# A decoder layer's attention output: 16-bit halves multiplied as the DMA turned them, instead of 32-bit halves made from them

**Profile.** How to read it: one execution, slowest core, us unless ns; L and a number is a source line. 1 busy time by engine, 2 the same in 40 slices (tenths; PEclk the granted TensorE clock), 3 DMA queues, 4 the chain that set the end, 5 groups by cost and what they waited for, 6 DMA issues and landing times.

```text
span 2050.5 us, 27875 instructions
## 1 busy us (share of the span) xinstructions
PE 1934.1 (94%) x8336; PEld 1556.2 (76%) x8336; DVE 1410.3 (69%) x2475; ACT 756.1 (37%) x1503; POOL 759.0 (37%) x823
## 2 busy tenths in 40 slices
PE   5999889989999879778999999999999999999999
PEld 4777767767777657566788888888888888888887
DVE  5999989997999869889655444554555554555443
ACT  3666546663666546445221111221112112121211
POOL 4787558874787548666011011111001100110000
PEclk9999999999999999989999999999999999999999
DMA  7666456652766446775012111111112111121102
GB/s 182 142 132 135 78 108 135 137 118 57 143 133 133 98 87 134 116 116 108 29 54 58 35 49 51 54 41 49 48 46 61 38 46 48 51 59 34 49 23 82
DMA packets 432035, 169.02 MB, mean 82 GB/s; under 512 B 353896, under 2 KB 406888, under 8 KB 431976
## 3 DMA queue, kind: packets, MB, share of 16 engines
q1 hardware_dynamic: 431976, 168.37, 37.4%
HBM read 79.44 MB, written 4.98 MB: 41 GB/s over the span
## 4 chain that ended last, share of the span: by engine, by line
PE 51%; DVE 0%; issue 0%; ACT 0%
PE bank L183 17%; PE bank L184 17%; PE bank L185 17%; PE bank L377 0%; DVE x L1467 0%; DVE inter_lo L1460 0%; DVE act_buf L1453 0%; ACT inter_hi L1406 0%
## 5 line engine op out<-in xcount | busy, mean ns | idle before, releaser
L353 POOL TENSOR_TENSOR dq_w<-dq_turned,scale_cols 128x512 f32<-128x512 f16 x90 | 105.8, 1176 | 858.3 <-DMA dq_turned<-dq_codes 815.3
L663 POOL TENSOR_TENSOR pT_lo<-turned,scale_col 128x512 fp32r<-128x512 f16 x272 | 306.0, 1126 | 77.6 <-DMA turned<-prob 73.4
L1110 DVE SCALAR_TENSOR_TENSOR prob<-prob,rinv 128x512 f16<-128x512 f32 x272 | 269.6, 991 | 9.7
L1396 ACT ACTIVATE act_buf<-bank 128x512 f32<-128x512 f32 x128 | 76.5, 598 | 497.5 <-PE bank L185 497.5
L969 ACT ACTIVATE pT_hi<-turned 128x512 fp32r<-128x512 f16 x272 | 171.3, 631 | 213.2 <-DMA turned<-prob 212.3
L959 ACT ACTIVATE prob<-bank,neg_max 128x512 f32<-128x512 f32 x272 | 185.6, 682 | 142.6 <-DVE neg_max L1116 142.3
L1453 DVE TENSOR_TENSOR act_buf<-act_buf,bank 128x512 f32<-128x512 f32 x128 | 87.9, 687 | 216.9 <-PE bank L185 216.9
L1107 DVE TENSOR_SCALAR prob<-prob,rinv 128x512 f16<-128x512 f32 x272 | 197.3, 725 | 44.6 <-DMA turned<-prob 24.6
L653 POOL TENSOR_TENSOR rsum<-rsum,scale_col 128x1 f32<-128x1 f32 x272 | 139.5, 513 | 166.1 <-ACT prob L959 166.1
L183 PE MATMUL bank<-wd_hi,inter_hi 128*128 128x512 f32 x512 | 199.4, 390 | 0.7 <-DVE x L1467 0.7
L1406 ACT ACTIVATE inter_hi<-act_buf 128x512 fp32r<-128x512 f32 x128 | 80.9, 632 | 322.1 <-DVE act_buf L1453 322.1
(11 more groups left out here) (157 smaller groups left out, 4380.5 us busy)
## 6 DMA issues: line engine op xcount, KB each, us to landing
scale_cols<-scales_T SPq DMA_DIRECT2D x96, 256.0 KB
wq_st<-in_L_attn_Wq_dram SPq DMA_DIRECT2D x64, 256.0 KB, 3.2
wo_st<-in_L_attn_Wo_dram SPq DMA_DIRECT2D x64, 256.0 KB, 3.0
turned<-prob SPq DMA_TRANSPOSE x272, 3.1
x<-in_x_dram SPq DMA_DIRECT2D x4, 1024.0 KB, 8.3
packed<-L_ffn_gate_W_packed_dram SPq DMA_DIRECT2D x16, 256.0 KB, 3.0
packed<-n_L_ffn_up_W_packed_dram SPq DMA_DIRECT2D x16, 256.0 KB, 3.1
packed<-L_ffn_down_W_packed_dram SPq DMA_DIRECT2D x16, 256.0 KB, 4.1
```

Of the source, the lines that this page charges most:

```text
L353: pool.tensor_tensor(dq[2][n % 2], dq[1][n % 2], scale_cols[:, n % 3, :], ALU.mult).then_inc(dq_weight, 1)
L663: pool.tensor_tensor(pT[p][1][:, :, j * P:(j + 1) * P], turned16[:, j, NT:2 * NT, :], scale_col[:].unsqueeze(2).to_broadcast((P, NT, P)), ...
L1110: dve.scalar_tensor_tensor(out=prob16[:, j % 2, 1, :], in0=prob[:, j % 2, :], scalar=rinv[:, p, j:j + 1], in1=prob16[:, j % 2, 0, :], op0= ...
```

**Starting point.**

| what | before |
|---|---|
| time, median of 3 runs (lowest to highest) | 2057.23 us (2051.67 to 2060.26) |
| the profiled execution: time, span | 2052.3 us, 2050.5 us |
| busy share of the span: PE, DVE, ACT, POOL | 94%, 69%, 37%, 37% |
| GpSimd copies the low half (`turned_lo`), x272 | 306.0 us, 1126 ns each |
| GpSimd scales the sums (`scale_sum`), x272 | 139.5 us, 513 ns each |
| ScalarE copies the high half (`turned_hi`), x272 | 171.3 us, 631 ns each |
| VectorE writes the high float16 half, x272 | 197.3 us, 725 ns each |
| VectorE writes the low float16 half, x272 | 269.6 us, 991 ns each |
| VectorE row maximum, x272 | 184.6 us, 679 ns each |

**Computes.**

```python
x = x + attention(layernorm(x), Wq, bq, Wk, bk, Wv, bv, Wo, bo)   # 16 query heads, one key and value head
x = x + cross(layernorm(x), ctx, Wq, bq, Wk, bk)
x = x + ffn(layernorm(x), gate, up, down)                         # 4-bit weights, 512 -> 4096 -> 512

def attention(x, ...):          # x: 4 batches x 512 tokens x 512
    q = (x @ Wq + bq).reshape(B, S, 16, 128)
    k, v = x @ Wk + bk, x @ Wv + bv                                # 128 wide, shared by the heads
    attn = softmax(einsum('bnhd,bmd->bnhm', q, k) / sqrt(128))
    return einsum('bnhm,bmd->bnhd', attn, v).reshape(B, S, 2048) @ Wo + bo

def cross(h, ctx, ...):
    attention = softmax(einsum('bnd,bmd->bnm', ctx @ Wq.T + bq, ctx @ Wk.T + bk))
    return einsum('bln,bmn->blm', h, attention)
```

**Change tried.** The value rows are scaled by a power of two for each of their 128 rows, split into float16 halves by VectorE, and turned by one DMA per batch into `v16`; the 32-bit pair `v`, its transposes on TensorE and its copies are gone. The float16 halves of the probabilities are multiplied as the DMA left them, in `turned16`, which now has two buffers for two heads; `pT` and both copies (`turned_hi`, `turned_lo`) are gone. VectorE inverts the sum and multiplies it by 16384 itself, and GpSimd's `scale_sum` is gone. The powers of two are taken out where the output of a head leaves PSUM (`v_back`), and where the cross product is added. The second layer norm's output `l2T` becomes a float16 pair too, scaled by 2048.

```diff
@@ VectorE @@
-    dve.wait_ge(rsum_scaled, START + tiles_before(b, h, j + 1))
-    dve.reciprocal(rinv[:, p, j:j + 1], rsum14[:, p, j:j + 1]).then_inc(rsum_inv, 1)
+    def values_scale(b):                      # once a batch, in first_heads at j == 0
+        n = b * 4
+        dve.wait_ge(item_pre, START + b * 2 + 2)
+        dve.tensor_reduce(v_max[:], vf, AX.X, ALU.max)
+        dve.tensor_reduce(v_min[:], vf, AX.X, ALU.min, negate=True).then_inc(v_prepared, 1)
+        dve.wait_ge(v_prepared, n + 1)
+        dve.tensor_scalar(v_max[:], v_max[:], v_min[:], SMALLEST, ALU.max, ALU.max).then_inc(v_prepared, 1)
...
+    def values_split(b):                      # once a batch, in first_heads at j == 1
...
+        dve.tensor_scalar(v_rows[:, 0, :], vf, v_factor[:], None, ALU.mult).then_inc(v_hi16_made, 1)
+        dve.wait_ge(v_hi16_made, b + 1)
+        dve.scalar_tensor_tensor(out=v_rows[:, 1, :], in0=vf, scalar=v_factor[:], in1=v_rows[:, 0, :],
+                                 op0=ALU.mult, op1=ALU.subtract).then_inc(v_split, 1)
+    def inverse_sum(b, h, p, j):              # ahead of minus_max of the next tile
+        dve.wait_ge(exp_made, START + tiles_before(b, h, j + 1))
+        dve.reciprocal(rinv[:, p, j:j + 1], rsum[:, p, j:j + 1]).then_inc(rsum_inv, 1)
+        dve.wait_ge(rsum_inv, tiles_before(b, h, j + 1))
+        dve.tensor_scalar(rinv14[:, p, j:j + 1], rinv[:, p, j:j + 1], P_SCALE, None, ALU.mult)\
+           .then_inc(rinv_scaled, 1)
+    def split(b, h, p, j):                    # behind minus_max, where normalise stood
+        dve.wait_ge(rinv_scaled, tiles_before(b, h, j + 1))
...
-    dve.tensor_scalar(prob16[:, j % 2, 0, :], prob[:, j % 2, :], rinv[:, p, j:j + 1], None,
+    dve.tensor_scalar(prob16[:, j % 2, 0, :], prob[:, j % 2, :], rinv14[:, p, j:j + 1], None,
                       ALU.mult).then_inc(p_hi16_made, 1)
@@ GpSimd @@
-    def scale_sum(b, h, p, j):
-        pool.wait_ge(exp_made, START + tiles_before(b, h, j + 1))
-        pool.tensor_tensor(rsum14[:, p, j:j + 1], rsum[:, p, j:j + 1], scale_col[:], ALU.mult)\
-            .then_inc(rsum_scaled, 1)
-    def turned_lo(b, h, p, j):
...
-        pool.tensor_tensor(pT[p][1][:, :, j * P:(j + 1) * P], turned16[:, j, NT:2 * NT, :],
-                           scale_col[:].unsqueeze(2).to_broadcast((P, NT, P)), ALU.mult)\
-            .then_inc(pt_lo_made, 1)
@@ ScalarE @@
-    def turned_hi(b, h, p, j):
...
-        act.activation(pT[p][0][:, :, j * P:(j + 1) * P], turned16[:, j, 0:NT, :], ACT.Copy,
-                       scale=1.0 / P_SCALE).then_inc(pt_hi_made, 1)
@@ DMA queue @@
-    if n >= NT:
-        sp.wait_ge(pt_hi_made, START + n - NT + 1)
-        sp.wait_ge(pt_lo_made, START + n - NT + 1)
-    sp.dma_start_transpose(turned16[:, j], prob16[:, j % 2].rearrange("p a n -> p (a n)"))\
+    sp.wait_ge(pv_mm, last_use(b, H, h))
+    if h < 2:
+        sp.wait_ge(xm_mm, START + b * NT)
+    sp.dma_start_transpose(turned16[:, h % 2, j], prob16[:, j % 2].rearrange("p a n -> p (a n)"))\
...
+    if i == 1 and j == NT - 1:
+        sp.wait_ge(v_split, b + 1)
+        sp.wait_ge(pv_mm, START + b * H)
+        sp.dma_start_transpose(v16[:].rearrange("p a c d -> p (a c) d"),
+                               v_rows[:].rearrange("p a n -> p (a n)")).then_inc(v_turned, 16)
@@ TensorE @@
-    pe.wait_ge(pt_hi_made, START + tiles_before(b, h, NT))
-    pe.wait_ge(pt_lo_made, START + tiles_before(b, h, NT))
+    for t in range(NT):
+        pe.wait_ge(p_turned[t], turn_count(b, h))
...
-    mm = mm3(pe, ps_pv[:], (v[0][:, c, :], v[1][:, c, :]),
-             (pT[p][0][:, c, :], pT[p][1][:, c, :]), c == 0, c == NT - 1)
+    mm = mm3(pe, ps_pv[:], (v16[:, 0, c, :], v16[:, 1, c, :]),
+             turned_probabilities(p, c), c == 0, c == NT - 1)
```

More of the change, by code:

```diff
@@ L46, in decoder_layer @@
     XH = H
-    LN1, CTX, KEY, VALT, XQ, XK, VAL = 0, 4, 6, 7, 8, 9, 10
-    ITEMS = 11
+    LN1, CTX, KEY, VALT, XQ, XK = 0, 4, 6, 7, 8, 9
+    ITEMS = 10
     SPLITS = ITEMS - 1
@@ L145, in decoder_layer @@
         exp_made = sem("exp_made")
-        rsum_scaled = sem("rsum_scaled")
         rsum_inv = sem("rsum_inv")
+        rinv_scaled = sem("rinv_scaled")
         p_hi16_made = sem("p_hi16_made")
+        v_prepared = sem("v_prepared")
+        v_hi16_made = sem("v_hi16_made")
+        v_split = sem("v_split")
+        v_turned = sem("v_turned")
         p_split = sem("p_split")
         p_turned = [sem(f"p_turned{n}") for n in range(4)]
-        pt_hi_made = sem("pt_hi_made")
-        pt_lo_made = sem("pt_lo_made")
         pv_mm = sem("pv_mm")
@@ L194, in decoder_layer @@
                        w_lo_made, v_made, in_lo_made, h_ready)
-        pool_started = (wq_lo_made, wo_lo_made, dq_weight, pt_lo_made, rsum_scaled, *p_turned)
+        pool_started = (wq_lo_made, wo_lo_made, dq_weight, *p_turned)
         def start(engine, sems):
@@ L410, in decoder_layer @@
             kT = pair("kT", [P, S])
-            v = pair("v", [P, NT, HD])
+            v_rows = sb("v_rows", [P, 2, S], F16)
+            v16 = sb("v16", [P, 2, NT, HD], F16)
+            v_max = sb("v_max", [P, 1])
+            v_min = sb("v_min", [P, 1])
+            v_factor = sb("v_factor", [P, 1])
+            v_back = sb("v_back", [P, 1])
             wkv_p = wg0
@@ L434, in decoder_layer @@
             prob16 = sb("prob16", [P, 2, 2, S], F16)
[L435 to L439, removed]
+            turned16 = sb("turned16", [P, 2, NT, 2 * NT, P], F16)
+            wkv = turned16[:, 0, 0:2].rearrange("p a c d -> p a (c d)").bitcast(F32)\
+                                     .rearrange("p a (c d) -> p a c d", c=KC)
+            xw = turned16[:, 0, 2].rearrange("p c d -> p (c d)").bitcast(F32).rearrange("p (a c) -> p a c", a=2)
             neg_max = sb("neg_max", [P, 2, NT])
             rsum = sb("rsum", [P, 2, NT])
-            rsum14 = sb("rsum14", [P, 2, NT])
             rinv = sb("rinv", [P, 2, NT])
-            pT = [pair(f"pT{n}", [P, NT, S]) for n in range(2)]
+            rinv14 = sb("rinv14", [P, 2, NT])
             at = [pair(f"at{n}", [P, S]) for n in range(2)]
-            l2T = pT[(H - 1) % 2]
-            xpT = pT[XH % 2]
+            l2T = sb("l2T_hi", [P, KC, S], F16), sb("l2T_lo", [P, KC, S], F16)
             wq_dram = wq_in.rearrange("(c p) (h d) -> p c h d", p=P, d=HD)
@@ L470, in decoder_layer @@
                        (H + 2, 2): KEY}
-            ITEMS_AFTER = (VALT, XQ, XK, VAL)
-            ITEM_BANK = [ps_q] * 4 + [ps_s[0], ps_s[1], ps_q, ps_q, ps_s[0], ps_s[1], ps_pv]
-            P_SCALE = 16384.0
+            ITEMS_AFTER = (VALT, XQ, XK)
+            ITEM_BANK = [ps_q] * 4 + [ps_s[0], ps_s[1], ps_q, ps_q, ps_s[0], ps_s[1]]
+            P_SCALE, H_SCALE = 16384.0, 2048.0
+            EXPONENT, ONE = 0x7F800000, 1 << 23
+            SMALLEST = 2.0 ** -90
             HALVES = (0, 1), (2, 3)
@@ L486, in turn_count, with turned_probabilities @@
                 return START + (b * (H + 1) + h + 1) * 16
[L488 to L493, removed]
+            def turned_probabilities(p, c):
+                return turned16[:, p, :, c, :], turned16[:, p, :, NT + c, :]
             def item_at(i, j):
@@ L619, in batch @@
                         load_codes(sp, 0)
+                    iteration(b, 1, more)
                     if more:
-                        sp.wait_ge(item_lo, split_count(b, VAL))
+                        sp.wait_ge(item_lo, split_count(b, XK))
+                        sp.wait_ge(v_split, b + 1)
                         sp.dma_start(ctx_sb[:], ctx_dram[b + 1]).then_inc(ctx_loaded, 16)
-                    iteration(b, 1, more)
                     for i in range(2, LAST + 1):
@@ L640, in _ @@
                 pool.memset(zero_col[:], 0.0).then_inc(const_made, 1)
-                pool.memset(scale_col[:], 1.0 / P_SCALE).then_inc(const_made, 1)
-                pool.wait_ge(const_made, 5)
+                pool.wait_ge(const_made, 4)
                 def add_bo(b, t):
@@ L670, in iteration @@
                     for j in range(NT):
[L671 to L674, removed]
                         if j == 0 and (at_work(i, -1, H) or (more and i == H - 1)):
@@ L686, in iteration @@
                                 .then_inc(wo_lo_made, 1)
-                        if not (isinstance(i, int) and i < 2):
-                            for h, p_h, t in turned_tiles(i, par, j):
-                                turned_lo(b, h, p_h, t)
                         if j == 1 and more and isinstance(i, int) and i == H - 1:
@@ L753, in item @@
                                      (hT[0][:, c, :], hT[1][:, c, :]), c == 0, c == KC - 1)
[L754 to L758, removed]
                     else:
@@ L792, in cross_product @@
                     if t == 0:
-                        pe.wait_ge(pt_hi_made, START + tiles_before(b, XH, NT))
-                        pe.wait_ge(pt_lo_made, START + tiles_before(b, XH, NT))
+                        for j in range(NT):
```

(82 more changed lines are left out.)

13 lines of the change are left out of this document (1 added, 12 removed).

**Effect.** The edit saved 3.0% of the run time.

The changed kernel takes 1994.82 us (median of 4 runs, 1992.69 to 1998.19), the kernel before 2056.2 us beside it: a ratio of 0.9704, 95% interval 0.9678 to 0.9729, or some 61 us.

A forecast was written before the change was run, and what follows sets the result against it. TensorE was taken to bound the kernel inside a batch, VectorE where the pipeline fills. About 18 us from 64 heads, 20 from filling and 5 from the last batch gave 2057 - 43 = 2014 us, 1980 to 2046 in 8 of 10.

The forecast's parts named there:

- the net term: Filling heads, each tile: VectorE gets back up to 0.65 us against one more small operation (reciprocal 0.15 us); 0.4 us net.
- Inside a batch TensorE sets the pace.: Steady heads: 48 matmuls 0.23 us apart take 11.0 of 11.5 us; removing waits gives at most 0.5 us per head.
- 16-bit operands: Matmuls inside a batch: at best 0.213 us instead of 0.23, over 12 of 48 matmuls 0.2 us per head.
- Filling, 20 us.: Where the pipeline fills, VectorE limits: 3 us from shorter writes, 2 from waits and clock, 5 us for each of four batches.
- The last batch, 5 us.: Last batch, where VectorE and GpSimd also prepare weights: may give 5 us more.
- The values' work: Values' reductions and split on VectorE: about 4 us a batch, but beside the cross product where TensorE is full; counted as nothing.
- the way to slower: VectorE's longer order on the chain from scores to next bank: 4 us a batch without relief, about 2075 us; slower 0.07.

**Why the prediction was right in its range and wrong in where the time was.**

The main cause of the gain is that GpSimd no longer copies the low half of every probability tile: those 272 copies of 1.1 us stretched VectorE's two writes of the halves, and in the kernel before VectorE's work set the time of a steady head. Three runs show it. With the copies taken from GpSimd alone and given to ScalarE in the kernel before, all else as it was, the time fell by 42 us (ratio 0.9792, 0.9775 to 0.9809). With GpSimd's copies and its scaling of the sums put back into the changed kernel, the copies read by nobody, it was back at 2055.28 us, 1.0013 of the kernel before (1.0003 to 1.0022). The same kernel without the copies took 1987.04 us (0.9683, 0.9667 to 0.9699): 68 us for copies that no engine reads and only the DMA queue waits for, two heads later. How the 61 us split is not shown in full: 42 us go with the copies where ScalarE has to make them instead, all else together is worth nothing while GpSimd copies (1.0013), and no single run assigns the 18 us or so between 0.9792 and 0.9704. In the profiled executions the move of the copies to ScalarE alone gave 45.8 us where the whole change gave 56.0: 4.2 of 6.4 us in the filling stretches, 11.0 of 14.7 in the steady heads, 13.5 where the change gave 10.8 from one batch to the next, and 17.0 of 23.9 in the last batch.

**What one copy does to VectorE.** The prediction said that the low half takes 1.41 us beside GpSimd's copy and 0.75 us without, that up to 0.65 us a tile come back, and that 0.4 us are left net of one small operation more. The pair of times was right, the net term was not: over all tiles the low half's mean fell from 991 to 765 ns and the high half's from 725 to 675 ns, 0.28 us together, and the small operation took 0.15 us. What was not seen is that GpSimd's other work does the same. In the changed kernel the weights' low halves still run on GpSimd, and a write of the high half beside one takes 0.97 us, alone 0.48 us (timeline, GpSimd and VectorE):

```profile
346.20 1.29 POOL L666 TENSOR_TENSOR wq_lo<-wq_st,wq_hi 128x512 fp32r<-128x512 f32 x1 [4.21 <-ACT wq_hi L949]
...
346.81 0.97 DVE L1103 TENSOR_SCALAR prob<-prob,rinv 128x512 f16<-128x512 f32 x1
...
350.05 0.48 DVE L1103 TENSOR_SCALAR prob<-prob,rinv 128x512 f16<-128x512 f32 x1
```

The write starts at 346.81, GpSimd ends at 347.49, and VectorE ends 0.29 us behind it, at 347.78: it seems to have been held until GpSimd was done, and some 0.2 us of its 0.48 us, an estimate from these rows, to have passed meanwhile. The Trainium skill says in "SBUF — State Buffer", section "Who interferes with whom", that VectorE's second pair of SBUF ports is GpSimd's only one, and that a VectorE instruction which needs it, for a two-port mode or for a second SBUF input beside a GpSimd instruction that reads SBUF, is blocked for the whole of a GpSimd instruction that started first. The trace agrees for the low half, which has two inputs in SBUF and took 1.41 us in place of 0.75 us; the high half has one, and its 0.97 us agree if it runs in a two-port mode, which no row shows. The same section of the Trainium skill says that a VectorE instruction with at most one SBUF input and no two-port mode does not contend with GpSimd. The trace agrees with this: the row maximum, read from PSUM, took 0.68 us before and 0.69 us after.

**"Inside a batch TensorE sets the pace."** This step failed for the kernel before. Its reckoning, 48 matmuls of 0.23 us in a head of 11.5 us, left 0.5 us, which the prediction took for TensorE's waits; together with the 16-bit operands it credited 0.3 us a head (for 64 heads that is 19 us; the 18 us of its sum are a slip). The gap was VectorE's doing. Four steady heads of the kernel before:

```profile
354.00:400.00 46.00, 45.41 (x192) 35.74 (x192) 44.07 (x73) 30.14 (x64) 37.05 (x41) 1.00 0.67 136
```

and of the changed one:

```profile
344.36:388.43 44.07, 44.07 (x195) 30.89 (x193) 42.27 (x89) 21.25 (x48) 10.34 (x8) 1.00 0.68 143
```

The columns are the window, its length, and the busy us of PE (TensorE), PEld (its weight loads), DVE (VectorE), ACT and POOL, so VectorE's is the third: 44.07 / 4 = 11.02 us a head of 11.50 before, 42.27 / 4 = 10.57 of 11.02 after. With GpSimd's copies put back into the changed kernel, read by nobody, it was 11.87 of 12.32, and with its scaling of the sums put back too, 11.08 of 11.56. In the three kernels in which GpSimd copies, the head is VectorE's busy time and 0.45 to 0.48 us. In the changed kernel that sum fits this window only. In its first batch VectorE has less work, 10.31 us a head, and the head is no shorter:

```profile
101.71:145.69 43.98, 43.98 (x194) 31.15 (x193) 41.23 (x89) 21.70 (x49) 10.24 (x8) 1.00 0.69 145
```

TensorE fills both windows of the changed kernel (44.07 of 44.07 and 43.98 of 43.98 us, against 45.41 of 46.00 before), and with the sums on GpSimd and no copies 9.70 us of VectorE work gave heads of 11.00 us again. VectorE's 9.70, 10.31 and 10.57 us make no difference, so 11.0 us is TensorE's own pace: VectorE held the heads above it in the kernel before, and the change took VectorE out of the way down to that floor. In the ten steady heads of three batches it gained 14.7 us, 0.49 us a head where 0.3 us were forecast, and for another reason.

**16-bit operands.** Forecast were 0.213 us a matmul and at best 0.2 us a head. The pace was met, 0.21 to 0.22 us; the steady head got 0.1 us (11.00 us with 16-bit operands and the sums on GpSimd, 11.09 us in the kernel before with the low copies on ScalarE, both with VectorE at 10.1 us or less). With the changed kernel's matmuls of probabilities times values put back on 32-bit operands a steady head took 11.13 us in place of 11.02, and the kernel 1994.35 us (ratio 0.9722, 0.9706 to 0.9738, beside 0.9704): nothing clear of noise.

**Filling, 20 us.** This term was mis-sized: the four filling stretches gained 6.4 us together, and the first batch's was 2.7 us slower, 36.1 us in place of 33.4. The relief was there, but VectorE's work in such a stretch (the third busy time) did not fall. The second batch's, before:

```profile
256.80:297.70 40.90, 34.30 (x134) 26.22 (x133) 33.01 (x59) 17.21 (x38) 20.25 (x28) 0.92 0.48 102
```

after:

```profile
250.01:289.20 39.19, 33.57 (x136) 20.30 (x134) 33.38 (x78) 12.55 (x29) 6.90 (x8) 0.96 0.52 114
```

The second small operation and the values' work fill what the shorter writes freed. The first batch's loss goes in part with the clock: the granted clock over that stretch was 0.81, and 0.90 before. With the probabilities times values on 32-bit operands, and VectorE's order as in the changed kernel, the stretch took 34.2 us at 0.90. With the sums scaled by GpSimd as before it took 33.1 us, also at 0.90, so the inversion that VectorE now does ahead of the next row maximum may cost the rest; no run tried that order by itself.

**The last batch, 5 us.** Mis-sized the other way: from head 3 to the last matmul of the cross product it gained 23.9 us. In the six heads that prepare weights (scores of head 8 to scores of head 14) VectorE lost 13.3 us of work and the stretch 13.3 us. Before:

```profile
828.84:930.20 101.36, 80.22 (x289) 60.41 (x288) 83.78 (x135) 48.27 (x102) 63.76 (x67) 0.88 0.74 114
```

after:

```profile
795.70:883.77 88.07, 75.30 (x290) 48.34 (x289) 70.45 (x159) 35.66 (x78) 22.42 (x18) 0.92 0.83 133
```

VectorE's integer steps on the weight codes gave 8.5 us of the 13.3 us. One set of them before, with what GpSimd did beside it:

```profile
835.55 1.67 POOL L353 TENSOR_TENSOR hn<-hn,scale_cols 128x512 f32<-128x512 f16 x1
837.18 1.08 POOL L663 TENSOR_TENSOR pT_lo<-turned,scale_col 128x512 fp32r<-128x512 f16 x1
...
836.11 1.26 DVE L308 TENSOR_SCALAR code_bits<-packed 128x256 int32<-128x256 int32 x1
837.40 1.14 DVE L316 SCALAR_TENSOR_TENSOR code_bits<-code_bits 128x256 int32<-128x256 int32 x1
838.58 0.29 DVE L319 TENSOR_SCALAR code_bits<-code_bits 128x256 int32<-128x256 int32 x1
```

In the changed kernel the three take 0.28, 0.43 and 0.29 us. The second stood beside a copy (3.6 us in all five sets), the first beside GpSimd's multiplication of the weights by their scales (4.9 us), which the change left in and which only no longer meets them. Nor does work fall into time one for one here: with the low copies on ScalarE in the kernel before, VectorE lost 12.7 us in these six heads and the stretch 8.4 us. The change of batch, for which nothing was forecast beyond the filling, gave another 10.8 us over three batches; with the low copies on ScalarE alone it gave 13.5 us, so the copies on GpSimd account for this too.

**The values' work and the way to slower.** Four microseconds a batch were said to lie beside the cross product and to cost nothing. The cross product does run beside them, but they stand in the filling stretch, behind the batch's first score, which starts at 250.01 us in the second batch:

```profile
252.44 0.68 DVE L1067 TENSOR_REDUCE v_max<-ctx_sb 128x1 f32<-128x512 f32 x1
...
258.33 0.75 DVE L1087 SCALAR_TENSOR_TENSOR v_rows<-ctx_sb,v_factor,v_rows 128x512 f16<-128x512 f32 x1
```

From the first of these to the end of the last they are 3.2 us of VectorE. What they cost no run shows by itself; with them in place and the sums scaled by GpSimd this stretch took 38.2 us, 2.7 us less than before. The longer order of VectorE was feared as the way to slower. In the changed kernel its price is not clear of noise: with the sums scaled by GpSimd as before, and so one small operation less on VectorE, the kernel took 1987.04 us (ratio 0.9683, 0.9667 to 0.9699) beside 0.9704 (0.9678 to 0.9729). Where unwaited copies made VectorE the limit, the same edit was worth 28 us (2083.79 and 2055.28 us, ratios 1.015 and 1.0013).

In sum, 43 us were forecast and 61 us came. The direction, the range and the stretching of VectorE's writes held; what limits a steady head, and with it the place of the gain, did not. That the total fell into the range is in part luck: the filling brought 14 us less than its term, the last batch 19 us and the change of batch 11 us more. A better reading was to be had from the rows: VectorE was busy for 0.96 of a steady head, and its busy time had the time held up by GpSimd in it.

**What to carry to other kernels.**

Work on GpSimd can cost VectorE time even if nobody reads what it makes: price a GpSimd instruction that reads and writes SBUF by the VectorE instructions that start during it, and try it on ScalarE if that has room, as was worth 42 us here. Where two engines are both near full, add up each one's time per step with its gaps; a wait that always ends at the same distance from another engine's last instruction may only mark a loop that a third engine closes. To tell what a wait costs from what the work itself costs, put the work back with nobody waiting for it.

**What the runs showed of the hardware.**

GpSimd's copies, unwaited, took the changed kernel from 1994.82 to 2083.79 us. That is 89 us for 272 copies, 0.33 us each, and VectorE's two writes grew by 0.33 us together in the means (765 to 1034 ns and 675 to 733 ns): the growth of VectorE's instructions was paid in full. The idle times name no such cause. The releaser that the profile gives for TensorE's gap was "issue", VectorE's query half or ScalarE's exponential, and VectorE itself showed little idle time, 0.45 to 0.48 us a steady head while GpSimd copied, because the time held up lies inside the duration of its instruction.
